# TensorE's program written out for 32 batches beside engines that loop

## The edit

TensorE's program gets `run_through` in place of `iterate`: the same start and end, and steps 2 to 28 all written out by the host, with no loop. Those steps are then static: their waits have constants, and the waits under `if it.static` are issued in them too. The other four engines keep `iterate` with the loop of three batches. The arithmetic and its order on every engine are the same.

```diff
--- before.py
+++ after.py
@@ -111,6 +111,14 @@
         for u in range(RING):
             step(Iteration(eng, base, u, cache))
     for it in range(LOOP_TO, STEP_TO):
+        step(Iteration(eng, it, 0, {}))
+    last(Iteration(eng, 0, 0, {}))
+
+
+def run_through(eng, first, step, last):
+
+    first(Iteration(eng, 0, 0, {}))
+    for it in range(STEP_FROM, STEP_TO):
         step(Iteration(eng, it, 0, {}))
     last(Iteration(eng, 0, 0, {}))
 
@@ -1714,7 +1722,7 @@
                 feed_forward(at, 31)
 
             pe.wait_ge(s_const, N_CONST)
-            iterate(pe, first, step, last)
+            run_through(pe, first, step, last)
```

## The computation

```python
def attn(x, ln_w, ln_b, wq, wk, wv, wo):
    y = _layernorm(x, ln_w, ln_b)
    q = jnp.einsum('bsd,hde->bhse', y, wq)          # k, v likewise
    scores = jnp.einsum('bhse,bhte->bhst', q, k) / math.sqrt(HEAD)
    weights = jax.nn.softmax(scores + causal, axis=-1)
    a = jnp.einsum('bhst,bhte->bshe', weights, v)
    return a.reshape(*a.shape[:-2], -1) @ wo + x

def ffn(h, W, b, lora_down, lora_up, down_aux, up_aux):
    low = up_aux @ (lora_up @ (lora_down @ down_aux))
    return h @ W.T + b + h @ low.T

x = _layernorm(x + attn(x, ...))      # x: (32, 256, 128), float32
x = _layernorm(x + ffn(x, ...))
```

## Where the time went without the edit

| | |
|---|---|
| time, median of 3 runs | 515.22 us (508.92 to 516.69) |
| time of the profiled execution | 512.2 us |
| its span | 510.3 us |
| mean granted TensorE clock | 0.922 of full speed |
| PE busy | 414.7 us (81%), 9905 matmuls |
| DVE busy | 343.3 us (67%) |
| ACT busy | 287.5 us (56%) |
| POOL busy | 223.4 us (44%) |
| code loaded by DMA (q8) | 88 packets, 1.44 MB |

### Its profile

The page is one execution under the profiler, slowest core; times in us unless marked ns, Lnnn a source line. Parts: engine busy times, 40 slices in busy tenths (PEclk is TensorE's granted clock), DMA queues, the critical chain, the costliest instruction groups (busy, mean ns, idle before and its releaser), DMA issues. The chain is left out here.

```text
span 510.3 us, 23945 instructions
## 1 busy us (share of the span) xinstructions
PE 414.7 (81%) x9905; PEld 337.7 (66%) x9905; DVE 343.3 (67%) x1020; ACT 287.5 (56%) x615; POOL 223.4 (44%) x368
## 2 busy tenths in 40 slices
PE   6779889888998878949984996799499768889992
PEld 2347767676777667738773785677387657767771
DVE  4477657777877657837782877587288737767843
ACT  2355656666666546626661755466266636665670
POOL 7734333555444335533452535155335525532145
PEclk9788799999999889988995989799789979999996
DMA  2676566665666446662664556366636546774021
GB/s 67 158 186 163 150 158 160 160 168 132 153 168 164 128 114 171 170 170 65 167 160 122 121 142 165 94 170 170 162 80 177 154 104 150 169 166 103 25 65 31
DMA packets 73190, 70.18 MB, mean 138 GB/s; under 512 B 10187, under 2 KB 68418, under 8 KB 68418
## 3 DMA queue, kind: packets, MB, share of 16 engines
q1 hardware_dynamic: 71770, 67.78, 53.5%
q10 hardware_dynamic: 1320, 0.85, 0.7%
HBM read 47.07 MB, written 21.02 MB: 133 GB/s over the span
## 5 line engine op out<-in xcount | busy, mean ns | idle before, releaser
L941 DVE TENSOR_REDUCE rowmax<-max_bank 128x2 f32<-128x512 f32 (+3 forms) x352 | 217.7, 633 | 120.3 <-PE max_bank L1256 116.2
L597 ACT ACTIVATE probs<-score_bank 128x512 f32<-128x512 f32 x320 | 176.5, 598 | 15.8 <-PE score_bank L1275 9.7
L1275 PE MATMUL score_bank<-qx,kx 118*64 118x128 bf16 (+1 forms) x2048 | 129.3, 218 | 8.3 <-issue 8.0
L1256 PE MATMUL max_bank<-kx,qx 118*64 118x128 bf16 (+1 forms) x2048 | 127.8, 220 | 0.6 <-issue 0.5
L1297 PE MATMUL pv_bank<-probs,v_ext 128*32 128x256 f32 (+3 forms) x2048 | 90.0, 320 | 37.2 <-issue 37.2
L1275 PEld LDWEIGHTS score_bank<-qx,kx 118*64 118x64 bf16 x2048 | 103.9, 113 | 20.2 <-issue 18.9
L1252 PE MATMUL max_bank<-kx,qx 74*64 74x128 bf16 (+1 forms) x1024 | 85.8, 215 | 27.1 <-DMA kx<-k_rows 24.2
L1297 PEld LDWEIGHTS pv_bank<-probs,v_ext 128*32 128x32 f32 x2048 | 61.6, 115 | 60.6 <-issue 41.4
L1256 PEld LDWEIGHTS max_bank<-kx,qx 118*64 118x64 bf16 x2048 | 89.5, 116 | 4.6 <-issue 0.8
L1280 PE MATMUL score_bank<-qx,kx 74*64 74x128 bf16 (+1 forms) x1024 | 81.2, 210 | 1.0 <-issue 1.0
L477 POOL TENSOR_SCALAR ve<-mv 128x6 f32<-128x6 f32 (+2 forms) x40 | 12.4, 311 | 158.6 <-DVE mv L925 158.5
(11 more groups left out here) (99 smaller groups left out, 550.2 us busy)
## 6 DMA issues: line engine op xcount, KB each, us to landing
kx<-k_rows SPq DMA_DIRECT2D x94, 192.0 KB
qx<-q_rows SPq DMA_DIRECT2D x64, 192.0 KB
qx<-q_rows SPq DMA_DIRECT2D x32, 208.0 KB
q_rows<-parts SPq DMA_DIRECT2D x32, 192.0 KB, 4.5
k_rows<-parts SPq DMA_DIRECT2D x31, 192.0 KB, 3.6
xa<-in_x SPq DMA_DIRECT2D x32, 128.0 KB, 3.9
xr<-in_x SPq DMA_DIRECT2D x32, 128.0 KB, 4.2
out<-y SPq DMA_DIRECT2D x32, 128.0 KB, 6.3
```

The lines of the kernel that those rows point to most:

```text
L597: act.activation(probs[:, unit, :], score_bank[SCORE_BANK[unit]][:, :], ACT.Exp, scale=SCALE)\
L941: dve.tensor_reduce(to, b[:, 0:n * width].rearrange("p (w s) -> p w s", s=width), AX.X, ALU.max)\
L1256: ins = pe.matmul(b[which * BLOCK:(which + 1) * BLOCK, at + masked:at + width], q[0:MASKED_ROWS, h, s], k[0:MASKED_ROWS, h, masked:width], ...
L1275: ins = pe.matmul(b[which * BLOCK:(which + 1) * BLOCK, at:at + masked], k[0:MASKED_ROWS, h, t], q[0:MASKED_ROWS, h, block * BLOCK:block * ...
```

## Expected

It took TensorE, in turns with its own program, to bound the kernel: 515 us, less 32 us from a faster batch pace, plus 6 us for the other engines' returns, gives 489 us; predicted 488 us, between 473 and 502 us.

## Measured

The kernel now needs 5.5% less time.

With TensorE's program written out the kernel took 492.71 us (median of 10 runs, 480.39 to 500.5) against 515.95 us for the kernel before (10 runs beside it): a ratio of 0.945, 95% interval 0.934 to 0.957. Every ratio here is taken over the fast executions alone, since a kernel also has somewhat slower ones, and so it is not the quotient of the medians. The profiled execution took 485.7 us, its span is 483.8 us. The prediction said 488 us, 473 to 502.

What follows compares the result with a forecast made beforehand.

Steps and rivals of the forecast that it cites:

- The gross term, 49 us: TensorE's six loop returns: 37.2 us idle before pv plus 2 us each for a lower clock, 49 us removed.
- The kept term, 32 us: Eighteen loop batches speed up from 15.3 us to the straight part's 13.6 us, 1.8 us gained each, 32 us.
- The give-back for the others' returns, 6 us: Other engines still jump back six times, no longer hidden under TensorE's gap: 1 us lost per return, 6 us.
- The way to the other side: Returns of DVE, ACT and SyncE stop TensorE in turn, plus short stalls: about 527 us; slower by over 2%, chance 0.02.

## Review

### Why the prediction was right

**The main cause.** What the kernel before lost is the jump at the end of each turn of TensorE's loop. Before the first matmuls behind it (pv of an older batch) TensorE sat idle six times, 37.2 us in all, with nothing to wait for but its own code; written out, 1.1 us is left there, and the time fell from 515.95 to 492.71 us, a ratio of 0.945 (0.934 to 0.957). A loop of one turn of 21 batches, whose waits still compare with computed values but which takes no jump, took 488.4 us beside 490.3 us for the changed kernel: the jump costs, not the loop's arithmetic. With TensorE alone looping and all others written out the kernel took 515.5 us, with six stops of 36.1 us in all: the other engines' jumps have no part in the stop.

**What the stop is made of.** The trace has the time of each 16 KB packet of TensorE's code queue (88 packets, 1.44 MB before; 79 packets, 1.29 MB after). Below they are set beside the stops, in us from the start of the stop. On the right is the same looping kernel with few transfers: each transfer that spreads Q and K over the heads brings one row and leaves out the other 23 to 25 (446.1 us; with TensorE written out 419.1 us).

```
kernel before                               few transfers, same loop
stop    code block    restart behind it     stop    code block    restart behind it
3.41    0.46 to 1.78  1.63                  3.13    0.46 to 1.51  1.62
7.21    4.44 to 5.44  1.77                  2.94    0.34 to 1.28  1.66
7.32    4.27 to 5.56  1.76                  2.99    0.35 to 1.23  1.76
6.08    3.02 to 4.37  1.71                  3.55    0.97 to 1.90  1.65
7.10    4.33 to 5.41  1.69                  3.13    0.42 to 1.45  1.68
6.12    3.11 to 4.43  1.69                  3.05    0.45 to 1.37  1.68
```

In each stop one block of code arrives, in 0.9 to 1.4 us, and TensorE starts again 1.6 to 1.8 us behind it. With few transfers the block starts 0.3 to 1.0 us into the stop and the whole takes about 3.1 us. In the kernel before it starts 3.0 to 4.4 us in, in five stops of six. The transfers in the second stop of the kernel before (the last two numbers are their share and GB/s):

```profile
220.87:228.08 7.21, 0.00 (x1) 0.03 (x2) 1.34 (x4) 0.73 (x2) 3.27 (x4) 0.84 0.84 212
```

and in the second stop with few transfers:

```profile
194.39:197.33 2.94, 0.00 (x1) 0.03 (x1) 1.35 (x4) 0.73 (x2) 2.86 (x4) 1.00 0.09 25
```

The share is 0.84 at 212 GB/s in the one and 0.09 at 25 GB/s in the other. So the traffic doubles a stop: the block starts later. What it waits for, the trace does not show. The first stop before, at a share of 0.86 too, has its block at 0.46 us: traffic makes a late block likely and not certain. The Trainium skill, "Runtime: NRT & Kernel Launch", section "Instruction fetch mechanics", says that a taken branch outside the loaded pages waits for a transfer of the target page; the trace agrees, one packet of 16 KB in every stop. The same section says that crossing a block in straight code is mostly hidden; with few transfers and TensorE written out the trace agrees (no such stop at all), and under the full traffic it does not (see the short stops below).

**The gross term, 49 us.** The prediction took 37.2 us for the stops and 2 us for each of six returns for the lower clock behind them. The stops are right (their ends lie 45 to 47 us apart, not 46 to 47, which changes nothing). That the clock is lower behind a return is right too. The kernel before, across one stop (the third number from the end is the granted clock):

```profile
216.00:221.00 5.00, 4.87 (x121) 3.82 (x119) 4.36 (x18) 3.77 (x9) 1.79 (x3) 1.00 0.51 126
...
229.00:230.00 1.00, 1.00 (x21) 0.81 (x17) 0.00 (x0) 0.00 (x0) 0.00 (x0) 0.50 0.05 16
231.00:232.00 1.00, 1.00 (x26) 1.00 (x24) 0.50 (x1) 0.20 (x1) 0.00 (x0) 0.50 0.00 0
...
233.00:234.00 1.00, 1.00 (x24) 0.76 (x20) 0.88 (x2) 0.69 (x3) 0.17 (x1) 1.00 0.00 0
```

The clock is 1.00 (2.4 GHz) up to the stop and 0.50 (1.2 GHz) until after 232 us. With few transfers, looped against written out, busy time differs by 9.4 us, 1.6 us for each return. In the full kernel it fell by only 3.5 us of the 12. The written-out kernel stops for other reasons, and its clock falls then as well: behind a stop of 2.68 us of the changed kernel the granted clock is 0.50, and pairs of matmuls take 0.35 us that take 0.22 us elsewhere.

```profile
222.92 0.22 PE L1264 MATMUL max_bank<-kx,qx 118*64 118x128 bf16 x2
...
249.49 0.32 PE L1260 MATMUL max_bank<-kx,qx 74*64 74x128 bf16 x2 [2.68 <-issue]
249.57 0.35 PE L1264 MATMUL max_bank<-kx,qx 118*64 118x128 bf16 x2
```

The granted clock there:

```profile
250.00:252.00 2.00, 2.00 (x37) 2.00 (x34) 1.39 (x2) 0.71 (x2) 0.00 (x0) 0.50 0.07 16
```

**The kept term, 32 us.** The prediction did not book the gross sum. It took the pace of the part before the first return, 13.6 us for a batch, for what TensorE would reach, against 15.3 us in the loop. In the stretch from 185 to 410 us the changed kernel runs at 13.8 us a batch and the one before at 15.2 us. This is the step that made the forecast right. Its size was too large by 6 to 7 us: 18 batches at 1.4 us are 25 us and not 32, and the span fell by 26.5 us. The 6 us of the next term, taken off for another reason, made up for most of it, which is luck. The profile says what took the rest of the gross sum: waits for kx up by 6.5 us, and 17.9 us of short stops in written-out code, ten of which last 0.97 to 2.7 us (the kernel before had 11.5 us of them outside the six stops). Each of the ten ends 1.3 to 1.7 us behind the end of a code block, as the stops of the jump do, and the block before came 6.1 to 9.4 us earlier, where with few transfers, looping, nine in ten come 3.4 to 5.6 us apart. With few transfers and TensorE written out no such stop is left. So these are late code blocks as well, and they need no jump.

**The give-back for the others' returns, 6 us.** Not shown in size, and wrong in its reason. The prediction let the other engines' jumps cost 1 us a turn through DVE, which would free the banks of the maxima late; TensorE waits 0.6 us for DVE's maxima in the changed kernel. With all engines written out the kernel took 483.7 us against 490.3 us, but the ratios to the kernel before, 0.936 (0.931 to 0.941) and 0.939 (0.932 to 0.947), are 2 us apart and overlap, and its profiled span of 483.4 us is that of the changed kernel, 483.8 us. The wait for kx was shorter, 23.4 us against 30.7 and 32.0 us, and the stops without a cause longer, 22.0 us against 17.9 us. Whether the others' jumps cost anything stays open.

**The way to the other side**, returns of the others costing as much as TensorE's and stopping it in turn (527 us), did not come: TensorE's unexplained stops fell from 48.7 to 17.9 us. The short stalls that it named did grow, from 11.5 to 16.8 us, far less than the 36.1 us that went before pv. The code queue of the other engines has no packet of 8 KB between 182 and 449 us of the span before, nearly six turns of 46 us: their code stays loaded. TensorE's body of 3 x 308 matmuls with their weight loads is fetched anew in each turn: 36 packets of 16 KB started in the four turns from 228 to 412 us.

### What to carry to other kernels

Where the engine that sets the time idles before the first instruction of a loop's body, with no cause, at even distances, the turn of the loop costs it: here 4 to 5 us of the kernel's time for each return (27.0 us for six with few transfers, 23 and 27 us between medians in the full kernel), for stops of 2.9 to 7.3 us. With few transfers nearly all that the jumps took came back (18.8 us of stops and 9.4 us of busy time); under the full traffic half of the gross sum of 49 us did. Take away those jumps on that engine alone, by writing out or by a longer body with fewer turns; a loop that the trace shows to stay loaded can stay. Forecast the gain not from the stops but from the pace of a stretch that has no return (here 13.6 us a batch, and 13.8 us came), since what the stops hid (transfers not yet there, late code) comes to light when they go.

### What the runs showed of the hardware

A code block of 16 KB moved in 0.9 to 1.7 us in four traces (the kernel before, the changed one, and the two with few transfers), but its start waited up to 4.4 us in a stop in which the transfers had a share of 0.84. TensorE went on 1.3 to 1.8 us after the block had landed, whether a jump or straight code had asked for it. With the spreading of Q and K cut to one row a transfer, straight code ran through 79 blocks with no stop before a matmul that lacked a cause, and TensorE was busy for 39.00 us of 39 at the full clock.
